# Groups every five places, routing for two groups at once, two transpose banks, and the residual addition on GpSimd

**Profiler page.** One profiled execution on the slowest core, in us unless ns is written; L12 is line 12 of the kernel. 1 busy time (PEld: TensorE's weight loads), 2 busy tenths in 40 slices (PEclk: granted clock), 3 DMA queues, 4 the chain that ended last, 5 costly groups with the idle time before them and its releaser, 6 DMA issues.

```text
span 1271.5 us, 20773 instructions
## 1 busy us (share of the span) xinstructions
PE 1119.8 (88%) x6848; PEld 1014.9 (80%) x6848; DVE 712.3 (56%) x1863; ACT 516.3 (41%) x913; POOL 399.5 (31%) x349
## 2 busy tenths in 40 slices
PE   3566999998899998899999898999999999999860
PEld 2355778887778887778888787999999999997650
DVE  4545584465585456485456562446355454454885
ACT  2313243434243433333433342545455455553543
POOL 2411306111205211205211464244344344213554
PEclk9766899999899999899999898999999999999985
DMA  4595113113313112412203533244243242255774
GB/s 141 176 348 158 67 68 123 45 67 106 128 67 117 51 56 96 150 52 92 91 34 117 190 130 122 72 116 107 53 129 92 63 133 48 48 150 172 232 250 146
DMA packets 85493, 146.26 MB, mean 115 GB/s; under 512 B 10516, under 2 KB 61848, under 8 KB 85408
## 3 DMA queue, kind: packets, MB, share of 16 engines
q1 hardware_dynamic: 69072, 117.69, 27.7%
q0 software_dynamic: 16336, 27.48, 8.6%
HBM read 76.34 MB, written 68.78 MB: 114 GB/s over the span
## 4 chain that ended last, share of the span: by engine, by line
PE 67%; DVE 12%; issue 9%; POOL 4%; ACT 4%; DMA 2%; SPq 1%; DVEq 0%; POOLq 0%; ACTq 0%
PE bank L1022 20%; PE bank L1024 20%; PE bank L1023 19%; DVE sb_st L1245 3%; PE bank L1044 2%; PE bank L1127 2%; POOL sb_t_scale L818 2%; ACT sb_ln_o L864 1%; DVE sb_xn L1265 1%; POOL sb_x L451 1%; DVE sb_mv L1249 1%; PE bank L1034 1%; PE bank L1091 1%; PE bank L1158 1%; PE bank L1063 1%
## 5 line engine op out<-in xcount | busy, mean ns | idle before, releaser
L1496 DVE TENSOR_TENSOR sb_act<-bank,sb_act 128x512 f32<-128x512 f32 (+2 forms) x240 | 148.7, 620 | 428.0 <-PE bank L1024 384.6
L1022 PE MATMUL bank<-sb_h_hi,sb_wup_lo 128*128 128x512 f32 (+2 forms) x960 | 359.0, 374 | 12.9 <-DVE sb_h_lo L1466 7.1
L1023 PE MATMUL bank<-sb_h_lo,sb_wup_hi 128*128 128x512 f32 (+2 forms) x960 | 355.0, 370 | 0.0
L1024 PE MATMUL bank<-sb_h_hi,sb_wup_hi 128*128 128x512 f32 (+2 forms) x960 | 354.8, 370 | 0.0
L949 ACT ACTIVATE sb_act<-bank 128x512 f32<-128x512 f32 (+2 forms) x240 | 130.1, 542 | 451.1 <-PE bank L1024 400.8
L1022 PE MATMUL bank<-sb_wdn_hi,sb_act_lo 128*128 128x256 f32 (+1 forms) x848 | 252.3, 298 | 19.2 <-DVE sb_act_lo L1472 16.8
L1024 PE MATMUL bank<-sb_wdn_hi,sb_act_hi 128*128 128x256 f32 (+1 forms) x848 | 242.2, 286 | 0.0
L1023 PE MATMUL bank<-sb_wdn_lo,sb_act_hi 128*128 128x256 f32 (+1 forms) x848 | 241.5, 285 | 0.0
L1022 PEld LDWEIGHTS bank<-sb_h_hi,sb_wup_lo 128*128 128x128 f32 x960 | 184.8, 193 | 33.7 <-issue 7.9
L1024 PEld LDWEIGHTS bank<-sb_h_hi,sb_wup_hi 128*128 128x128 f32 x960 | 184.1, 192 | 23.9
L1023 PEld LDWEIGHTS bank<-sb_h_lo,sb_wup_hi 128*128 128x128 f32 x960 | 184.9, 193 | 18.2
(11 more groups left out here) (194 smaller groups left out, 1432.0 us busy)
## 6 DMA issues: line engine op xcount, KB each, us to landing
sb_xin<-in_L_ffn_W_dram SPq DMA_DIRECT2D x28, 512.0 KB, 4.5
sent_scratch<-sb_act SPq DMA_DIRECT2D x8, 1548.0 KB, 20.1
sb_xin<-in_L_attn_x_dram SPq DMA_DIRECT2D x16, 512.0 KB, 4.5
sb_x<-in_L_attn_x_dram SPq DMA_DIRECT2D x16, 512.0 KB, 5.3
x_scratch<-sb_x SPq DMA_DIRECT2D x16, 512.0 KB, 5.8
hT_scratch<-sb_hr SPq DMA_DIRECT2D x16, 512.0 KB
sb_hfull<-hT_scratch SPq DMA_DIRECT2D x16, 512.0 KB, 4.1
y_scratch<-sb_ysb SPq DMA_DIRECT2D x14, 512.0 KB, 3.1
```

Source lines behind the costliest of these rows:

```text
L1022: t_.matmul(o, a_lo, b_hi, start=start, stop=False, skip_group_check=True)
L1023: t_.matmul(o, a_hi, b_lo, start=False, stop=False, skip_group_check=True)
L1024: return t_.matmul(o, a_hi, b_hi, start=False, stop=stop, skip_group_check=True)
L1496: v.tensor_tensor(act[:, m % 2, 0:c.w], bank[(4 if c.wide and m % 2 else 0) + 1][:, 0:c.w], act[:, m % 2, 0:c.w], ALU.mult).then_inc(act_o ...
```

**Old kernel.**

| what | value |
|---|---|
| time, median of 3 runs | 1281.27 us (1276.0 to 1282.33) |
| the profiled execution: its own time, and span | 1273.61 us, 1271.5 us |
| busy in the span: TensorE, VectorE, ScalarE, GpSimd | 88%, 56%, 41%, 31% |
| 480 to 660 us, inside the loop: TensorE, VectorE, ScalarE, GpSimd busy | 169.04, 103.33, 67.62, 43.83 of 180 us; granted clock 0.97 |
| 0 to 110 us, the head: TensorE, VectorE busy | 56.07, 59.48 of 110 us; granted clock 0.77 |
| first read of hT back for the shared chunks (chain of work that ended last) | starts at 110.20 us, 4.99 us |
| low half of the first expert chunk's tokens (same chain) | 787.03 us |

**Reference program.**

```python
x = x + layernorm(attn(layernorm(x), Wqk, Wv, Wo, tau))     # channel attention: 16 x 16 per head, from x^T x
x = x + layernorm(ffn(layernorm(x), ln_g, ln_b, Wr, W1, W3, W2, W1s, W3s, W2s))

# ffn: h = layernorm(x) * g + b
logits = h @ Wr                                   # 7 routed experts
top_vals, top_idx = top_k(logits, 2); gates = softmax(top_vals)
pos = cumsum(onehot(top_idx)) - 1; keep = pos < CAPACITY   # all first choices, then all second choices
xe[idx, pos] = h[tok]                             # 7 experts, 732 places each
ye = (silu(xe @ W1) * (xe @ W3)) @ W2
out = gates * ye[idx, pos] summed over the two + (silu(h @ W1s) * (h @ W3s)) @ W2s
```

**Patch.** The groups of a batch stand five places apart instead of four, with other offsets. Logits are copied out of PSUM for each group; choosing the two experts, counting and placing is done once for two groups (tiles twice as wide, at places given for each pair). Transposes of both halves go to banks 6 and 7; the logits move to bank 7, the counts have bank 6, and a new semaphore r_read says that the counts were read. The residual addition o_add is issued on GpSimd with the same waits. The counts of later tiles are added by one wide matmul for each tile instead of one for each pair of tiles. The sends stand at other places and wait for the pair; the index computation moves from place 14 to place 21 behind the loop.

```diff
-            for name, at in (("x_stats", 1), ("x_norm", 3), ("x_turn0", 4), ("x_part", 5), ("x_low0", 5), ("x_turn1", 6),
+            for name, at in (("x_stats", 0), ("x_norm", 3), ("x_turn0", 4), ("x_part", 5), ("x_low0", 6), ("x_turn1", 6),
...
-            for name, at in (("o_mix", 0), ("o_stats", 1), ("o_norm", 3), ("o_add", 5), ("u_stats", 6),
-                             ("u_norm", 9), ("u_turn0", 10), ("u_turn1", 12), ("u_route", 13), ("r_top", 14), ("r_next", 15),
-                             ("u_count", 17), ("u_slot", 18), ("u_place", 19)):
-                timetable[38 + 4 * q + at].append((name, q))
-        for q, at in enumerate((58, 84, 88, 92)):
+            for name, at in (("o_mix", 0), ("o_stats", 1), ("o_norm", 3), ("o_add", 5), ("u_stats", 7),
+                             ("u_norm", 9), ("u_turn0", 11), ("u_turn1", 12), ("u_route", 14), ("u_copy", 15)):
+                timetable[38 + 5 * q + at].append((name, q))
+        for pair, places in enumerate(((59, 59, 61, 62, 63), (70, 72, 74, 75, 76))):
+            for name, at in zip(("r_top", "r_next", "u_count", "u_slot", "u_place"), places):
+                timetable[at].append((name, pair))
+        for q, at in enumerate((65, 69, 84, 88)):
             for t in range(GT):
                 timetable[at + t].append((f"u_send{t}", q))
...
-            return 2 if isinstance(b, int) and b == 0 and q % 2 else 4
-
-
-        def x_bank(b, k):
-
-            return 6 + k if isinstance(b, int) and b == 0 else 7
+            return 2 if isinstance(b, int) and b == 0 and q == 1 else 4
+
...
-        INDEX_AT = 14
+        INDEX_AT = 21
...
+            def o_add(b, q):
+                pool.wait_ge(lno_ok, OPEN + b * GB + (q + 1))
+                pool.wait_ge(xres_in[q % 2], b * (16 * (GB // 2)) + 16 * (q // 2 + 1))
+                v.tensor_tensor(x2[:, q % 2, :, :], ln_o[:, :, :], x2[:, q % 2, :, :], ALU.add).then_inc(x2_ok, 1)
+
...
-                        pool.wait_ge(r_slot, OPEN + b * GB + (q + 1))
+                        pool.wait_ge(r_slot, OPEN + b * 2 + (q // 2 + 1))
...
-                    s.activation(xT_hi[:, k, q * GW:(q + 1) * GW], bank[x_bank(b, k)][:, :],
-                                 ACT.Copy).then_inc(xthi_ok, 1)
+                    s.activation(xT_hi[:, k, q * GW:(q + 1) * GW], bank[6 + k][:, :], ACT.Copy).then_inc(xthi_ok, 1)
...
                     if k == 0:
                         pe.wait_ge(xn_ok, OPEN + b * GB + (q + 1))
                         pe.wait_ge(xtlo_ok, OPEN + b * (2 * GB) + 2 * q)
-                    elif not (isinstance(b, int) and b == 0):
-                        pe.wait_ge(xtlo_ok, OPEN + b * (2 * GB) + (2 * q + 1))
+                    if k == 0 and q != 1:
+                        pe.wait_ge(r_read, OPEN + b * 2 - (1 if q == 0 else 0))
+                    if k == 1 and q == 0:
+                        pe.wait_ge(lg_ok, OPEN + b * GB)
                     for t in range(GT):
-                        ins = t_.transpose(bank[x_bank(b, k)][:, t * P:(t + 1) * P], xn[:, t, k * P:(k + 1) * P], ident[:, :])
+                        ins = t_.transpose(bank[6 + k][:, t * P:(t + 1) * P], xn[:, t, k * P:(k + 1) * P], ident[:, :])
                     ins.then_inc(xt_ps, 1)
...
-                    pe.wait_ge(lno_ok, OPEN + (q - 1))
+                    pe.wait_ge(lno_ok, OPEN + (q - 1 if q == 2 else q))
...
                     if k == 0:
                         pe.wait_ge(u_ok, OPEN + b * GB + (q + 1))
-                        pe.wait_ge(xtlo_ok, OPEN + b * (2 * GB) + 2 * GB)
-                    pe.wait_ge(hT_ok, OPEN + b * (2 * GB) + (2 * q + k))
+                        pe.wait_ge(hT_ok, OPEN + b * (2 * GB) + 2 * q)
+                        if q == GB - 1:
+                            pe.wait_ge(r_read, OPEN + b * 2 + 1)
+                    else:
+                        pe.wait_ge(lg_ok, OPEN + b * GB + q)
                     for t in range(GT):
-                        ins = t_.transpose(bank[7][:, t * P:(t + 1) * P], u[q][:, t, k * P:(k + 1) * P], ident[:, :])
+                        ins = t_.transpose(bank[6 + k][:, t * P:(t + 1) * P], u[q][:, t, k * P:(k + 1) * P], ident[:, :])
                     ins.then_inc(ut_ps, 1)
                 return step
 
             def u_route(b, q):
                 pe.wait_ge(hT_ok, OPEN + b * (2 * GB) + (2 * q + 2))
-                pe.wait_ge(lg_ok, OPEN + b * GB + q)
                 for t in range(GT):
                     for k in range(KC):
-                        ins = t_.matmul(bank[6][:, t * 8:t * 8 + E], hr[:, k, t * P:(t + 1) * P], wr[:, k, :],
+                        ins = t_.matmul(bank[7][:, t * 8:t * 8 + E], hr[:, k, t * P:(t + 1) * P], wr[:, k, :],
                                         start=(k == 0), stop=(k == KC - 1))
                 ins.then_inc(lg_ps, 1)
 
-            def u_count(b, q):
-                pe.wait_ge(r_oh, b * GB + (q + 1))
-                pe.wait_ge(r_slot, OPEN + b * GB + q)
-                t_.matmul(counts, earlier[:, :], oh[:, q % 2, :, :, :].rearrange("p t c e -> p (t c e)"),
+            def u_count(b, pair):
+                pe.wait_ge(r_oh, b * 2 + (pair + 1))
+                if pair == 0:
+                    pe.wait_ge(hT_ok, OPEN + b * (2 * GB) + 5)
+                else:
+                    pe.wait_ge(hT_ok, OPEN + b * (2 * GB) + 2 * GB)
+                    if not (isinstance(b, int) and b == B - 1):
+                        pe.wait_ge(xtlo_ok, OPEN + (b + 1) * (2 * GB) + 3)
+                t_.matmul(counts, earlier[:, :], oh[:, :, :, :].rearrange("p t c e -> p (t c e)"),
                           start=True, stop=False, skip_group_check=True)
-                of = [oh[:, q % 2, t, :, :].rearrange("p c e -> p (c e)") for t in range(GT)]
-                for t in range(1, GT):
-                    for s in range(t):
-                        t_.matmul(counts[:, t * 2 * E:(t + 1) * 2 * E], onesb[:, :], of[s],
-                                  start=False, stop=False, skip_group_check=True)
-                for t in range(GT):
-                    ins = t_.matmul(totals, onesb[:, :], of[t], start=False, stop=(t == GT - 1),
-                                    skip_group_check=True)
+                for s in range(2 * GT):
+                    rest = 2 * GT - s
+                    ins = t_.matmul(bank[6][:, (s + 1) * 2 * E:(2 * GT + 1) * 2 * E], onesb[:, :],
+                                    oh[:, s:s + 1, :, :].rearrange("p a c e -> p a (c e)").broadcast_to([P, rest, 2 * E]),
+                                    start=False, stop=(s == 2 * GT - 1), skip_group_check=True)
                 ins.then_inc(r_cnt, 1)
...
+            def u_copy(b, q):
+                g = b * GB + q
+                dve.wait_ge(lg_ps, OPEN + g + 1)
+                v.tensor_copy(lg[:, q % 2 * GT:(q % 2 + 1) * GT, :], logits).then_inc(lg_ok, 1)
+
...
+            def top(c, ch):
+                over_e = lambda a: a.rearrange("p (t a) -> p t a", a=1).broadcast_to([P, 2 * GT, E])
+                of_e = rank[:, :].rearrange("p (a e) -> p a e", a=1).broadcast_to([P, 2 * GT, E])
...
+            def r_top(b, pair):
+                ch = Chain(dve, r_chain, (b * 2 + pair) * R_STEPS)
+                dve.wait_ge(lg_ok, OPEN + b * GB + (2 * pair + 2))
+                ch.link(top(0, ch))
+                v.scalar_tensor_tensor(out=lg[:, :, :], in0=oh[:, :, 0, :], scalar=-BIG, in1=lg[:, :, :],
+                                       op0=ALU.mult, op1=ALU.add).then_inc(r_top_ok, 1)
+
+            def r_next(b, pair):
+                ch = Chain(dve, r_chain, (b * 2 + pair) * R_STEPS + 5)
+                dve.wait_ge(r_top_ok, b * 2 + (pair + 1))
+                top(1, ch).then_inc(r_oh, 1)
+                for q in (2 * pair, 2 * pair + 1):
+                    cut = slice(q % 2 * GT, (q % 2 + 1) * GT)
+                    v.tensor_tensor(u[q][:, :, GAP], best[:, 1, cut], best[:, 0, cut], ALU.subtract)
...
+            def u_slot(b, pair):
+                ch = Chain(dve, s_chain, (b * 2 + pair) * S_STEPS)
+                over_t = carry[:, :, :].rearrange("p (a c) e -> p a c e", a=1).broadcast_to([P, 2 * GT, 2, E])
+                dve.wait_ge(r_cnt, b * 2 + (pair + 1))
...
+                dve.sem_inc(r_read, 1)
+
+            def u_place(b, pair):
+                ch = Chain(dve, s_chain, (b * 2 + pair) * S_STEPS + 2)
+                by_tile = lambda a: a.rearrange("p t c e -> p (t c) e")
```

More of the change, by code:

```diff
@@ L119, in sandwich_kernel @@
         base = sb("base", [P, 2, E])
-        lostid = sb("lostid", [P, GT * 2])
+        lostid = sb("lostid", [P, 2, GT * 2])
         ebase = sb("ebase", [P, ST - ST // 2])
@@ L197, in sandwich_kernel @@
         blank = act[:, :, :].rearrange("p s n -> p (s n)")[:, 0:SPARE * UW]
[L198 to L204, removed]
+        lg = sb("lg", [P, 2 * GT, E])
+        same = sb("same", [P, 2 * GT, E])
+        best = sb("best", [P, 2, 2 * GT])
+        first = sb("first", [P, 2 * GT])
```

(67 more changed lines are left out.)

**After the run.** Run time went down by 1.6%.

The changed kernel takes 1258.79 us (median of 4 runs, 1256.82 to 1260.63) against 1279.34 us (1276.0 to 1282.33): a ratio of 0.984, interval 0.9807 to 0.9873, so 20.6 us less. Measured again beside another kernel it was 1262.68 us against 1282.27 us, 0.983 (0.9805 to 0.9855).

What follows compares the result with a forecast made beforehand. The prediction took TensorE to set the loop's time, busy 169.0 of 180 us. Gains of 19 us in three passes and 4 us ahead, less 8 us behind the loop, gave 15 us: 1266 us, range 1253 to 1280 us.

Steps and rivals of the forecast that it cites:

- The time, 1266 us (1253 to 1280): Whole kernel: 19 us from three passes plus 4 ahead of the loop less 8 behind it, 15 us gained.
- The gain of a pass is the waits that go, 6 to 7 us: In each loop pass, TensorE's removed waits are the gain: 6 to 7 us a pass, 19 us for three.
- The three waits of 5.9 us: TensorE's waits in one pass for normalised output (2.2 us), hr (2.2) and the single transpose bank (1.5) should go.
- The counting of the second pair of groups keeps 2.5 us of wait: In a pass, about 2.5 of 3.3 us before counting stays, waiting for VectorE's low half of the next batch's transpose.
- The addition and the halved chains pay only where TensorE waits: In the loop, moving the addition to GpSimd and halving routing chains gain only TensorE's waits, since VectorE is not full.
- The head, 4 us: Ahead of the loop, the first group's routing and the fourth normalisation move into the loop, taking 4 us off.
- The part behind the loop, 8 us of stall: After the loop, sends wait for the second pair until about 759 us, first gather near 784 us; 8 us stall.

**Why the prediction was right, and where its terms were off.**

The main cause of the outcome: in the three passes of the loop, whose pace TensorE sets, TensorE stands idle less and is busy less. In the first pair of traces the passes became 7.1, 5.2 and 5.4 us shorter: its idle time in them fell from 37.0 to 27.8 us, its busy time from 546.7 to 538.1 us. The head became 7.1 us shorter, and the part behind the loop gave back 9.2 us. The time fell by 20.6 us in the first runs and by 19.6 us in the second ones; how it divides over the stages is less sure, as a second execution of the changed kernel had passes of 187.8, 194.4 and 193.6 us instead of 187.1, 189.7 and 189.2 us, at a granted clock of 0.96 instead of 0.98 in the last two.

Two pieces make it. The groups five places apart with suited offsets, added alone to the kernel before, gave 9.7 us of 19.6 us side by side with the whole change (0.9908 of the time before; 0.9859 when it ran the first time). Routing two groups at once on two transpose banks gives the rest: with one bank, and the addition on VectorE in both, the kernel took 1.0081 instead of 0.9809 of the time before, and with routing one group at a time it took 0.9891, where the changed kernel with a part behind the loop of the same length (the last batch's second pair placed earlier) took 0.9778. Two banks with one group at a time were no faster than the spacing alone, which suggests that the second bank pays by what it lets the pairs do.

- **The time, 1266 us (1253 to 1280).** It was 1258.8 us. The sum of 15 us, 19 from the passes and 4 from the head less 8 behind the loop, stands against 17.8, 7.1 and 9.2 us in the traces, 15.4 us with the rest. The other 5 us of the median is not in any term: nearly all timed executions of the kernel before had a granted clock of 0.927 to 0.938, its profiled one 0.941, and the changed kernel's had 0.942 to 0.944 at first and 0.938 to 0.947 when it ran again. The prediction had no term for the clock, and why it differs is not shown.
- **The gain of a pass is the waits that go, 6 to 7 us.** This step missed. In the second pass the idle time fell by 2.4 us, from 12.5 to 10.1 us, and in the second execution of the changed kernel by 0.4 us. The three waits of 5.9 us that were to go did go: those for the normalised output (2.2 us), for the transposed tokens that routing multiplies (2.2 us) and for the single transpose bank (1.5 us) are not among the waits of the pass any more. But 3.1 us for VectorE's low halves, 0.5 us before, took much of it back.
- **The counting of the second pair of groups keeps 2.5 us of wait, for the bank of the next batch's transposes.** The mechanism was right, the size 3.9 us.
- **What made up for both** is 2.8 us less TensorE busy time in that pass, for which the prediction had no term. The matmuls that count the tokens of each expert took 1.54 instead of 2.95 us, 18 of them instead of 44, and the routing products 7.4 instead of 8.7 us. So the pass came out near its forecast, 5 to 7 us shorter, by a sum whose terms were off in both directions; that is luck.
- **The addition and the halved chains pay only where TensorE waits.** For the addition this holds in the loop: back on VectorE, the passes stayed within 0.9 us. But the step left out its price. In the head GpSimd takes 2.4 us for it instead of 1.2 us and holds up VectorE, whose first two normalisations take 3.5 us instead of 1.4 us; with the addition back on VectorE the head was 3.9 us shorter than in the first trace of the changed kernel, and 1.1 to 3.4 us shorter than in three other traces with the addition on GpSimd. That the whole kernel is faster so is not shown (0.9809 against 0.984, with intervals that overlap). For the chains the step was worth more than it got: they were given no term of their own, and undoing them cost about 5 us a pass by the times.
- **The head, 4 us.** 7.1 us in this pair of traces, mis-sized. The routing of the first group and the fourth normalisation behind the attention did leave it, and so did the third group's normalisation ahead of the feed-forward, which the forecast did not name: it starts at 107.0 us before, ahead of the first pass, and at 117.3 us after, inside it. The size is loose, as the head of the kernel with the spacing alone ended at 111.4 us in one execution and at 118.3 us in another.
- **The part behind the loop, 8 us of stall.** 9.2 us longer, with a wait of 10.7 us for the first gather, by the mechanism named. With the 24.8 us added that head and passes had gained, the second pair's first send stands at 759.0 us and the first gather at 785.6 us, where 759 and 784 us were forecast. With the last batch's second pair two to three places earlier the wait was 0.9 us, that part 88.9 instead of 96.1 us long, and the kernel took 1250.06 us.

What stays open: how the rest of the change divides between pairs and banks, and what sets the clock. Each undone variant had to take places and waits of its own, so the runs show that both pieces are needed, not a price for each.

**What to carry to other kernels.**

In an interleaved timetable the distance in places between a step and what it waits for is the quantity to look at: one spacing with two sets of offsets gave 1.0152 and 0.9859 (0.9908 when repeated) of the same kernel's time. Look also at the waits that come in place of those that go: here they took back some 3.5 of the 5.9 us of a pass. Work that is done for two groups at once ends later for the first of them; where it feeds a serial chain of transfers at the end of a stage, place it earlier there than in the steady part. And before work is moved to an idle engine, look whether its place is hidden everywhere that it runs: in the head, where the addition took 2.4 us on GpSimd instead of 1.2 us on VectorE, it was not.

**What the runs showed of the hardware that was not expected.**

GpSimd's addition from SBUF stops a VectorE instruction: one of 0.41 us took up to 2.54 us. Durations of the normalisation (min, median, max in ns) in the changed kernel, and with the addition on VectorE:

```profile
L1386 DVE TENSOR_SCALAR sb_rows<-sb_x,sb_mv,sb_rstd x32: 402/407/2535, 92.8 to 681.6; 128x256 f32<-128x256 f32 x32
```

```profile
L1386 DVE TENSOR_SCALAR sb_rows<-sb_x,sb_mv,sb_rstd x32: 403/408/412, 88.3 to 677.2; 128x256 f32<-128x256 f32 x32
```

The long one met the 2.4 us addition and lasted until the addition ended: the addition at 96.11 us, the four normalising instructions at 96.26 us. Without the addition beside them none of these took over 0.412 us. The Trainium skill, page "SBUF — State Buffer", section "Who interferes with whom", says that VectorE's tensor_scalar in a two-port mode and GpSimd share one pair of ports, and that whoever comes second is blocked until the first instruction has ended. The trace agrees with the block: it lasts for the whole addition. In which mode the normalisation ran no run here shows.

The granted clock differs between executions of one kernel: 0.96 and 0.92 in the first chunk of the changed kernel's second pass, which took 42.4 us and 45.5 us. The longest waits of that pass are the same in both (3.9 and 3.1 us), and the second has one more, 1.7 us for an activation on ScalarE. What sets it from one execution to the next the runs do not show.
